# Row groups joined from the last one, pad entries given addresses of their own, and all but 256 of the indexed writes put behind the repeat search

**Trace summary.** One profiled execution on the slowest core, in us unless ns is written; L12 is line 12 of the kernel. 1 busy time (PEld: TensorE's weight loads), 2 busy tenths in 40 slices (PEclk: granted clock), 3 DMA queues, 4 the chain that ended last, 5 costly groups with the idle time before them and its releaser, 6 DMA issues.

```text
span 3740.2 us, 53364 instructions
## 1 busy us (share of the span) xinstructions
PE 3289.1 (88%) x17573; PEld 2583.6 (69%) x17648; DVE 3071.4 (82%) x8229; ACT 889.0 (24%) x1603; POOL 1808.4 (48%) x1797
## 2 busy tenths in 40 slices
PE   2377777689599999999999979999999999999398
PEld 1253333268588888888888868888888888544266
DVE  6889999989599999999999958999999999566611
ACT  1374444422122222222222211222222221111021
POOL 1778787877777777777777730000000000233222
PEclk9787888689799999999999989999999999999599
DMA  9999999954867978888744595444444444344111
GB/s 304 316 313 319 314 314 312 320 170 142 302 217 250 320 267 302 283 284 302 265 146 139 155 94 130 154 140 151 142 149 145 147 140 163 115 118 121 32 31 21
DMA packets 628395, 752.73 MB, mean 201 GB/s; under 512 B 63466, under 2 KB 464864, under 8 KB 628120
## 3 DMA queue, kind: packets, MB, share of 16 engines
q1 hardware_dynamic: 410440, 576.31, 48.7%
q10 hardware_dynamic: 162512, 164.80, 13.0%
q0 software_dynamic: 55168, 8.19, 2.4%
HBM read 378.16 MB, written 371.01 MB: 200 GB/s over the span
## 4 chain that ended last, share of the span: by engine, by line
PE 61%; POOL 14%; DMA 10%; issue 9%; DVE 2%; SPq 1%; POOLq 1%; ACT 0%; ACTq 0%; DVEq 0%
PE bank L1538 26%; PE bank L1553 26%; POOL edge_table L617 12%; DMA edge_table<-work 7%; PE bank L1628 2%; DMA work<-edge_table 2%; PE bank L1646 2%; PE bank L1506 2%; POOL fin L640 1%; POOL fin L648 1%; POOLq L611 1%; PE bank L1519 1%; DVE work L1173 1%; PE bank L1497 1%; SPq L470 0%
## 5 line engine op out<-in xcount | busy, mean ns | idle before, releaser
L1173 DVE STREAM_TRANSPOSE work<-work 32x192 f32<-32x192 f32 (+1 forms) x5200 | 1910.9, 367 | 243.2 <-DMA work<-edge_table 92.6
L617 POOL DMA_INDIRECT edge_table<-payload,index x1568 | 1627.3, 1038 | 577.0 <-issue 540.3
L1538 PE MATMUL bank<-work 128*128 128x256 f32 (+1 forms) x5200 | 1162.6, 375 | 7.0 <-ACT work L811 5.1
L1553 PE MATMUL bank<-fin,work 128*128 128x256 f32 x5096 | 1159.3, 380 | 3.1 <-issue 2.5
L1538 PEld LDWEIGHTS bank<-work 128*128 128x128 f32 x5200 | 971.1, 190 | 145.0 <-ACT work L811 7.6
L1553 PEld LDWEIGHTS bank<-fin,work 128*128 128x128 f32 x5096 | 951.1, 192 | 121.9 <-issue 2.4
L819 ACT ACTIVATE work<-work 128x1024 f32<-128x1024 f32 (+1 forms) x325 | 366.3, 1127 | 1897.8 <-PE bank L1538 1798.2
L1041 DVE TENSOR_SCALAR work<-work,aout 128x512 bf16<-128x512 f32 (+3 forms) x1568 | 503.4, 396 | 49.6 <-PE bank L1407 41.5
L621 POOL MEMSET fin<- 128x128 f32 x1 | 0.2, 207 | 960.8 <-DVE work L1203 960.8
L1407 PEld LDWEIGHTS bank<-aout,work 128*128 128x128 bf16 x3920 | 142.8, 101 | 343.6 <-DVE work L1041 298.7
L1407 PE MATMUL bank<-aout,work 128*128 128x6 bf16 x3920 | 162.4, 168 | 187.4 <-DVE work L1041 185.9
(11 more groups left out here) (259 smaller groups left out, 1867.9 us busy)
## 6 DMA issues: line engine op xcount, KB each, us to landing
work<-edge_table SPq DMA_DIRECT2D x312, 1024.0 KB
edge_table<-work SPq DMA_DIRECT2D x32, 6272.0 KB, 43.4
edge_table<-work ACTq DMA_DIRECT2D x5, 25088.0 KB, 122.3
edge_table<-payload,index POOLq DMA_INDIRECT x1568
work<-feat_out_table SPq DMA_DIRECT2D x52, 128.0 KB
work<-edge_table SPq DMA_DIRECT2D x13, 512.0 KB
h_table<-ain ACTq DMA_DIRECT2D x7, 896.0 KB, 11.3
hT_table<-work ACTq DMA_DIRECT2D x49, 128.0 KB, 5.9
```

The costliest lines, as they stand in the source:

```text
L617: pool.indirect_dma_start(table, bass.IndirectOffsetOnAxis(index[:, t:t + 1], 0), payload[:, t, :], None).then_inc(landed[i], 16)
L1173: ins = nc.vector.transpose(t_iw[k % 2][s * Q:(s + 1) * Q, 0:nb, 0:TURN, q * Q:(q + 1) * Q].rearrange("p b i r -> p i b r"), t_buf[k % TBU ...
L1538: ins = mm(banks[2 + k % AB][:, f * D:f * D + nb * P], f_rows[:, i, f * P:(f + 1) * P], t_ow[:, i, 0:nb * P], start=i == 0, stop=i == SG - 1)
L1553: ins = mm(banks[4 + i // 2][:, i % 2 * D:(i % 2 + 1) * D], t_iw[k % 2][:, b, i, :], f_in[:, ch * CB + b, :], start=False, stop=last and i ...
```

**Timings so far.**

| what | before |
|---|---|
| median of 3 runs | 3743.73 us (3737.05 to 3753.18) |
| the profiled execution | 3741.96 us, span 3740.2 us |
| busy, share of the span | PE 88%, DVE 82%, POOL 48%, ACT 24% |
| comparisons of the repeat search, x1568 | 503.4 us, 396 ns of one; the last one starts at 760.7 us |
| indexed writes, x1568 | 1627.3 us, 1038 ns of one; 435 of them start between 100 and 762 us |
| first loads of the join issued | 768.0 us |
| clears of the ring, x32 | the last one is issued at 719.4 us; 29.8 to 50.2 us from issue to landing |
| clears made again, x5 | issued from 946.5 to 1707.1 us; 110.6 to 123.5 us from issue to landing |
| chain that ended last | PE 61%, POOL 14%, DMA 10%, issue 9%; L1538 26%, L1553 26%, L617 12% |

**Reference program.**

```python
dst = jnp.minimum((6250 * jax.random.uniform(key3, (200000,)) ** 2.0).astype(jnp.int32), 49999)
_o = jnp.argsort(dst, stable=True)
...
feat_in = h @ W_in + b_in
feat_out = h @ W_out + b_out
a_in = jax.ops.segment_sum(feat_in[src] * iw[:, None], dst, num_segments=N)
a_out = jax.ops.segment_sum(feat_out[dst] * ow[:, None], src, num_segments=N)
a = jnp.concatenate((a_in, a_out), axis=1)
xi = a @ W_x2i + b_x2i
...
x = x + gnn(layernorm(x), src, dst, edge_weight, edge_weight_n2)
x = x + ffn(layernorm(x))
```

**Modification.** The order of all work by key group is turned round: the search, the indexed writes and the join begin with the last key group (`window(p)`) and the last row group (`group(j)`), and the slots of the ring are cleared in that order. The number of key groups goes from 392 to 400, so 4,800 entries are pads; the pads of a key group get 512 different column numbers, where all had one. GpSimd waits for the clears once per octet, for the lowest row in it, instead of once per key group. After 8 octets (64 key groups, 256 indexed writes) GpSimd waits until the repeat search is done and then writes the other 42 octets. The preparation of the four parts of the edge list is done ahead of positions 0, 4, 10 and 16 of the search instead of 0, 8, 12 and 16. Left out of the diff: changed bounds for input that isn't sorted, one constant less, sizes of buffers, and `group(j)` for `j` in three more places.

```diff
@@ -31,7 +31,7 @@
     NW = 8 * (-(-EDGES // (8 * WE)))
-    if NW * WE < EDGES + WE:
+    if NW * WE < EDGES + 8 * WE:
         NW += 8
@@ -40,18 +40,25 @@
     ENTRIES = WC * P * WE
-    SPAN_MAX = 3584
+    OCT = 8
+
+    OCT_EARLY = 8
+
+    OCT_MAX = 3584
+    STEP_MAX = (OCT_MAX - OCT) // OCT
     HALF_AT = NODES // 2
-    assert NODES + 1 - HALF_AT < SPAN_MAX
-    OCT = 8
+    assert NODES + 1 - HALF_AT + OCT < OCT_MAX
     NOCT = NW // OCT
...
     RING = 32
-    assert RING % SG == 0 and SLOTS - RING <= RING and (RING - SG) * P == SPAN_MAX
+    assert RING % SG == 0 and SLOTS - RING <= RING and (RING - SG) * P == OCT_MAX
     RINGROWS = RING * P
+    window = lambda p: NW - 1 - p
+    group = lambda j: NG - 1 - j
     BLKS = NPAD // P
@@ -430,7 +437,7 @@
-        PREP_AT = {0: 0, 8: 1, 12: 2, 16: 3}
+        PREP_AT = {0: 0, 4: 1, 10: 2, 16: 3}
         STATS_AT, AGGR_AT, RSTD_AT, XHAT_AT, SUM_AT = 24, 40, 42, 44, 46
@@ -459,7 +466,8 @@
                     credit(s - 2)
-                sp.dma_start(ring_rows[s * P:(s + 1) * P, :].rearrange("p (b n) -> p b n", n=ZW),
+                at = (SLOTS - 1 - s) * P % RINGROWS
+                sp.dma_start(ring_rows[at:at + P, :].rearrange("p (b n) -> p b n", n=ZW),
                              zeros).then_inc(zero_in[s % 4], 16)
@@ -486,16 +494,18 @@
                 for i in range(SG):
-                    at = sp.value_load(base_i[0:1, SG * j + i:SG * j + i + 1], min_val=0, max_val=NPAD)
+                    at = sp.value_load(base_i[0:1, SG * group(j) + i:SG * group(j) + i + 1], min_val=0, max_val=NPAD)
                     sp.dma_start(fo_t[:, i, :], fo_table[bass.ds(at, P), :]).then_inc(fo_in, 16)
...
             for j in range(NG):
-                v = sp.value_load(needg_i[0:1, j:j + 1], min_val=16, max_val=16 * (U * NOCT + 1))
+                v = sp.value_load(needg_i[0:1, group(j):group(j) + 1], min_val=16, max_val=16 * (U * NOCT + 1))
                 for i in range(OCT):
                     sp.wait_ge(landed[i], v)
+                if j * SG >= RING:
+                    sp.wait_ge(zeroed, 16 * (RING + j - RING // SG + 1))
                 sp.sem_inc(rows_landed, 1)
-                at = j * SG * P % RINGROWS
+                at = group(j) * SG * P % RINGROWS
                 for ch in range(CHUNKS):
@@ -543,7 +553,8 @@
             pool.memset(zero, 0.0).then_inc(zero_ready, 1)
-            pool.memset(src_r[:, CF, :], PAD_SRC).then_inc(pads_ready, 1)
+
+            pool.iota(src_r[:, CF, :], pattern=[[3, U], [15, P]], base=PAD_SRC, channel_multiplier=0).then_inc(pads_ready, 1)
             pool.memset(dst_r[:, CF, :], PAD_DST).then_inc(pads_ready, 1)
@@ -602,17 +612,18 @@
                 pool.wait_ge(final, o + 1)
+                if o == OCT_EARLY:
+                    pool.wait_ge(windows_done, 2)
+
+                need = nc.values_load_multi_w_load_instructions(
+                    need_i[0:1, window(o * OCT) // OCT:window(o * OCT) // OCT + 1], engines=[mybir.EngineType.Pool],
+                    min_val=16, max_val=16 * (RING + (SLOTS - RING) // SG))[1]
+                pool.wait_ge(zeroed, need[0])
+                pool.sem_inc(issued, 1)
                 for u in range(U):
                     for i in range(OCT):
-                        w = o * OCT + i
-                        t = w * U + u
-                        if u == 0:
-                            if w % 4 == 0:
-                                needs = nc.values_load_multi_w_load_instructions(
-                                    need_i[0:1, w:w + 4], engines=[mybir.EngineType.Pool], min_val=16,
-                                    max_val=16 * (RING + (SLOTS - RING) // SG))[1]
-                            pool.wait_ge(zeroed, needs[w % 4])
-                            pool.sem_inc(issued, 1)
+                        p = o * OCT + i
+                        t = window(p) * U + u
                         pool.wait_ge(landed[i], 16 * (U * o + u + 1))
@@ -792,7 +804,8 @@
                     act.wait_ge(zeroed, 16 * (RING + j))
-                    act.dma_start(ring_rows[j * SG * P:(j + 1) * SG * P, :].rearrange("(p i) (b n) -> p (i b) n", p=P, n=ZW),
+                    at = group(j) * SG * P % RINGROWS
+                    act.dma_start(ring_rows[at:at + SG * P, :].rearrange("(p i) (b n) -> p (i b) n", p=P, n=ZW),
                                   zero.unsqueeze(1).to_broadcast([P, SG * 2 * NPAD // ZW, ZW])).then_inc(zeroed, 16)
@@ -893,8 +906,8 @@
             v.wait_ge(pads_ready, 5)
-            own(nc.vector.tensor_tensor(spread, dst_r[:, :, WE - 1], dst_r[:, :, 0], ALU.subtract))
-            own(nc.vector.tensor_scalar(spread, spread, float(SPAN_MAX), None, ALU.is_ge))
+            own(nc.vector.tensor_tensor(spread, next_first, dst_r[:, :, 0], ALU.subtract))
+            own(nc.vector.tensor_scalar(spread, spread, float(STEP_MAX), None, ALU.is_ge))
             nc.vector.tensor_tensor(back[:, :, 0:WE - 1], dst_r[:, :, 1:WE], dst_r[:, :, 0:WE - 1], ALU.is_lt)
@@ -971,35 +984,38 @@
-            v.wait_ge(const_ready, 7)
+            v.wait_ge(const_ready, 6)
             nc.vector.tensor_scalar(row_half, row_no, 0.5, None, ALU.add)
...
             own(nc.vector.tensor_tensor(last_row, dst_r[:, :, WE - 1], number, ALU.add))
-            own(nc.vector.tensor_copy(row_slot, last_row))
+            own(nc.vector.tensor_copy(row_slot, first_row))
             own(nc.vector.tensor_scalar(row_slot, row_slot, 7, None, ALU.logical_shift_right))
+            own(nc.vector.tensor_scalar(row_slot, row_slot, -1.0, float(SLOTS - 1), ALU.mult, ALU.add))
             nc.vector.tensor_scalar(need_a, row_slot, 1.0, float(RING), ALU.add, ALU.min)
...
             own(nc.vector.tensor_scalar(need_a, need_b, 16.0, None, ALU.mult))
-            nc.vector.tensor_tensor(below, first_row.unsqueeze(2).to_broadcast([P, WC, NG]),
-                                    limit.unsqueeze(1).to_broadcast([P, WC, NG]), ALU.is_lt)
+            nc.vector.tensor_tensor(below, last_row.unsqueeze(2).to_broadcast([P, WC, NG]),
+                                    limit.unsqueeze(1).to_broadcast([P, WC, NG]), ALU.is_ge)
             nc.vector.tensor_tensor(diag, ident.unsqueeze(1).to_broadcast([P, WC, P]),
...
             v.wait_ge(rows_summed, 1)
-            nc.vector.tensor_copy(need_i[0:1, :], banks[5][0:1, 0:NW]).then_inc(need_ready, 1)
+            nc.vector.tensor_copy(need_i[0:1, 0:NOCT], banks[5][0:1, 0:NW].rearrange("p (o i) -> p o i", i=OCT)[:, :, 0]).then_inc(need_ready, 1)
             own(nc.vector.tensor_reduce(n_f, banks[4][:, 0:WC * NG].rearrange("p (c j) -> p j c", c=WC), AX.X, ALU.add))
-            own(nc.vector.tensor_scalar(n_i, n_f, float(OCT - 1), None, ALU.add))
+
+            own(nc.vector.tensor_scalar(n_i, n_f, float(OCT - 1 - (WC * P - NW)), None, ALU.add))
             own(nc.vector.tensor_scalar(n_i, n_i, 3, None, ALU.logical_shift_right))
...
-            def prepare(c):
+            def prepare(e):
+                c = WC - 1 - e
                 n = min(P, NW - c * P) * U
...
                 d, r = dst_r[:, c, :], src_r[:, c, :]
-                if c:
-                    v.wait_ge(prep_act, 3 * c)
+                if e:
+                    v.wait_ge(prep_act, 3 * e)
                 else:
@@ -1037,13 +1053,13 @@
                 for u in range(U):
-                    t = w * U + u
+                    t = window(w) * U + u
                     ins = nc.vector.tensor_scalar(same_M[w % 2][:, M_AT[u]:M_AT[u + 1]], key_b[w % KB][:, P * u:WE],
...
             def finish(o):
-                s = slice(o * OCT * U, (o + 1) * OCT * U)
+                s = slice(NT - (o + 1) * OCT * U, NT - o * OCT * U)
                 v.wait_ge(totals, OCT * (o + 1))
@@ -1392,7 +1409,8 @@
                     pe.wait_ge(key_sb, w - 1)
-                mm(banks[6 + w % 2][:, :], pick_key[:, w % HW:w % HW + 1].to_broadcast([P, P]), key16[:, w // HW, :],
+                q = window(w)
+                mm(banks[6 + w % 2][:, :], pick_key[:, q % HW:q % HW + 1].to_broadcast([P, P]), key16[:, q // HW, :],
                    start=True, stop=True).then_inc(key_row, 1)
@@ -1401,11 +1419,11 @@
                 for x2 in range(U):
-                    at = (w % OCT * U + x2) * 8
+                    at = (window(w) % OCT * U + x2) * 8
                     for u in range(x2 + 1):
...
                         ins = mm(banks[4 + o % 2][:, at:at + 6], same_M[w % 2][:, m:m + P],
-                                 pieces_1[:, w * U + u, 0:6], start=u == 0, stop=u == x2)
+                                 pieces_1[:, window(w) * U + u, 0:6], start=u == 0, stop=u == x2)
                 ins.then_inc(totals, 1)
```

More of the change, by code:

```diff
@@ L67, in gnn_ffn @@
     ring_rows = table[0:SPARE_AT, :].rearrange("(r c) k -> r (c k)", c=NPAD)
-    records = nc.dram_tensor("edge_records", [ENTRIES + WE, 4], f32, kind="Internal").ap()
+    records = nc.dram_tensor("edge_records", [ENTRIES + OCT * WE, 4], f32, kind="Internal").ap()
```

(36 more changed lines are left out.)

**After the run.** Change in run time: -2.4%.

| | before | after |
|---|---|---|
| median | 3744.86 us (4 runs, 3737.05 to 3753.18) | 3654.89 us (4 runs, 3647.94 to 3660.51) |
| the profiled execution | 3741.96 us, span 3740.2 us | 3653.11 us, span 3651.4 us |
| first loads of the join issued | 768.0 us | 764.0 us |
| comparisons of the repeat search | 503.4 us, x1568, 396 ns | 495.9 us, x1600, 386 ns |
| first and last comparison starts | 54.2 and 760.7 us | 46.2 and 756.7 us |

The ratio is 0.9759, 95% interval 0.9731 to 0.9786: 90 us or 2.4% faster.

The account below looks back on a forecast made before the run. Two stages set the time: the repeat search, bound by VectorE's comparisons, and the join, bound by TensorE at 180.3 us per row group. Sum: 3742 - 42 - 42 + 13 - 10 = 3661 us, range 3635 to 3705.

Parts of the forecast that it names:

- The first wait: Join, row group 1: its load waits for GpSimd's writes, about 43 us late; from the last rows this goes, -42 us.
- The second wait: Join, row group from 2075.08 us: 222.1 us, not 180.3, while 704 one-address pads landed; spread, this goes, -42 us.
- The search's term: Repeat search: +13 us for 8 more key groups, -10 us in the sum for GpSimd being quiet after 64 groups.
- 8 more key groups: Repeat search: 8 more key groups, at 4 x 396 ns of comparison each, add 13 us.
- the quiet GpSimd: Repeat search: sets of four fall from 1.58 towards 1.52 us over some 250 groups, -12 us, entered as -10.
- cap the gain: Search: part of the -12 us from quiet GpSimd is capped by the clears, which end near 755 us.
- The way to the other side: 4,800 pads first, beside clears: at 60 ns each, clears and join start up to 285 us later, 3945 us; slower 0.06.

**Why the prediction was right, and where a term was not.**

The forecast was 3661 us, the measured median 3654.89. The main cause of the 90 us is that two waits in the join, which TensorE otherwise paces at 180 us per row group, are gone: one of about 40 us for indexed writes still to be made, and one of about 42 us for writes to repeated addresses.

**The first wait.** The prediction: the second row group's first product is about 43 us late because GpSimd has yet to write its rows; from the last rows, few key groups hold the first row groups' rows, so the wait goes. Right. The stretch from the join's first load to the same point in its third row group fell from 405.7 to 365.8 us, 39.9 us. With only the pads spread in the kernel before, TensorE still waited 43.0 us for the table's loads; with the turned order too, and GpSimd not paused, it waited 0.8 us, and the kernel took 49.9 us less on the same chip. The turned order was not run alone; its part is the difference of these two. The reason also holds in the other direction: with the pause added to the old order, where the first row group needs 13 octets and only 8 are there, TensorE waited 200.9 us for it, about 5 octets of 40.5 us. In the new order the whole backlog of 1,344 writes, 1,705 us long, cost the join nothing.

**The second wait.** The prediction: one row group took 222.1 us instead of 180.3 because the pads that land then share an address. Right, and the cause is shown, not only the time. With the pads alone spread in the kernel before, the row group took 180.3 us and the kernel 38 us less (ratio 0.9898). Two loads from the table during that row group, which had taken 39.07 and 34.49 us, left the chain that ended last. The prediction said that 704 pads have one address; they have two, one for each of the two last key groups. The cost comes all the same. About 33 of the 42 us were TensorE standing idle and, by an estimate from its busy times, 9.5 us slower matmuls, at a granted clock of 0.87 instead of 1.00 beside the wait.

**The search's term was mis-sized.** The prediction: 8 more key groups cost 13 us, the quiet GpSimd returns 10, so the join starts 3 us later. It started 4.0 us earlier. The whole change without the pause was traced twice; its last comparison starts at 769.1 and 762.2 us, against 760.7 before, so everything but the pause cost the search 8.4 and 1.5 us, not 13. With the pause, also traced twice, the last comparison starts at 756.7 and 757.0 us, 12.4 and 5.2 us earlier. One trace of a kernel fixes neither part to better than some 7 us; together they come out at about 4 us less than before in both traces of the whole change.

The working had two flaws. It priced a key group by the lengths of its four comparisons, 1.58 us. These overlap in the trace (503.4 us busy for 392 groups is 1.28 us a group), and with all other work the search went at 1.80 us a group. And it had the set of four get 0.06 us shorter for 250 groups beside a quiet GpSimd, which is 15 us and not the 12 put down. GpSimd was not quiet for so long either: it wrote its 256 writes until 477 us, when the comparisons of 207 of the 400 groups had started, which leaves 193.

The first comparison starts 8.0 us earlier, which the sum lacked. The part of the edge list that is prepared first is now the last one, with 16 key groups instead of 128, so several of its VectorE steps have 64 or 128 columns instead of 512 or 1,024. VectorE's steps on the payloads ahead of the first comparison, of the kernel before and then of after (start us, us), are two examples:

```profile
48.96 1.23 DVE L1030 TENSOR_TENSOR fin<-payload,aout 128x1024 f32<-128x1024 f32 x1
```

```profile
43.74 0.29 DVE L1046 TENSOR_TENSOR fin<-payload,aout 128x128 f32<-128x128 f32 x1
```

Most of this is moved, not saved: behind the first comparison this step now runs three times with 1,024 columns, where before it ran twice with 1,024 and once with 64.

**The clears did not cap the gain.** The prediction let the clears take back part of the pause's worth. With GpSimd quiet they sped up too, from 317 to 336 and 346 GB/s, and the last one was issued 24.5 us earlier. The 512-wide comparison fell to 480 ns from 550 to 755 us, as forecast:

```profile
L1057 DVE TENSOR_SCALAR work<-work,aout 128x512 bf16<-128x512 f32 x146 | 70.0, 480 | 9.2 <-PE bank L1425 8.8
```

In the same stretch before it was 514 ns. The second pair of traces supports this less: with the pause it took 491 ns and without 499, and the four comparisons of a set took 1.56 us in both, yet 146 sets fell into the stretch with the pause and 141 without. So shorter comparisons are not shown to be the whole of what the pause gives. The Trainium skill, DMA: Bandwidth & Descriptors, section "SWDGE vs HWDGE vs iDMA", has GpSimd writing the descriptors of its DMAs into the on-chip memory, where VectorE in a two-port mode locks it out. The trace agrees in so far as each indexed write of before kept GpSimd busy for 1.13 us beside the comparisons (550 to 650 us) and 0.96 us beside the join, though the clears run beside the first too; that it is this port, no run here shows.

**The way to the other side was real.** The prediction named it: 4,800 pads, written first, at 60 ns each, up to 285 us. With the pads put back at one address per key group the join started 222.8 us later, 46 ns a pad, and the kernel was 2.7% slower than before the change. The Trainium skill, DMA: Bandwidth & Descriptors, section "Rules for kernel authors", says of a repeated index in one indexed write that "each duplicate's write (or read-modify-write of the original destination) goes out on its own". The 47 ns for each pad, one after the other, agree with that. Here writes of different key groups, each to its own repeated address, did not overlap either: side by side, an octet's eight would have cost an eighth of the 222.8 us, about 28 us by estimate.

**What stays open.** The pause was worth 15.4 us by medians of five runs on one chip, but 5.2 us in the start of the join in that pair's traces. In the other pair of traces, whose two kernels were not run beside each other, it was 12.3 us. Why it swings was not tried. Nor is it known why the whole change saved 105.3 us on that chip and 90 us in the first measurement: the kernel after took nearly the same time (3655.47 and 3654.89 us), the kernel before did not (3760.77 and 3744.86 us). So the 9 us between the forecast gain of 81 us and the measured 90 are less than these two measurements of the gain differ.

**What to carry to other kernels.**

Where a consumer needs all writes into a region, look at how many writes each region takes: begin with the regions that need few, and a slow producer can run more than 1,300 writes behind without being waited for. Turning the order also turns what was last into the first: 704 pads cost 42 us at the end, and the 4,800 that stand at the start now would have cost 223 us; give pads addresses of their own before moving them. And the pause shows that the parts don't add up one by one: alone it cost 201 us, behind the turned order it gave 15.

**What the runs showed of the hardware.**

- Indexed writes of 8 bytes to one address in device memory went at 47 ns each while nothing but such pads was written, and delayed the kernel by 46 ns (4,800 of them) and 59 ns (704) each. They held up most other traffic: beside them the rate, nearly all of it clears, fell from 318 to 39 GB/s while the DMA engines read as fully busy. A high DMA share with a low rate is the sign to look for. Spread over 512 columns, 24 and 120 bytes apart, the same number of pads left the rate at 333 GB/s.
- The rate while the clears ran depended on GpSimd's indexed writes beside them: 315 to 318 GB/s with 62 to 70 of them in 100 us, 346 GB/s with none.
- A 512-wide comparison on VectorE took 480 and 491 ns with GpSimd quiet and 499 to 537 ns beside its indexed writes. The narrower ones did not follow throughout: the 256-wide one took 346 and 358 ns with GpSimd quiet and 339 to 343 ns beside the writes.
